# Five engines with stage lists of their own: a two-layer audio block on one Trainium2 core, rescheduled

## The chip, the cores and the metric

The kernel runs on one core of a Trainium2 chip. The core has five engines with queues of their own: PE (TensorE, matrix products), DVE (VectorE), ACT (ScalarE), POOL (GpSimd) and SP (SyncE, which here issues all DMAs). Each engine works through its queue in order and stops at a wait until a semaphore has reached a count. The metric is the device time of one launch in microseconds (us).

## The reference

The input `x` is 16 sequences of 250 steps with 256 features. Per sequence, with 251 steps after the first part:

```
h  = conv32(pad(x)) @ Wv.T @ Wo.T + biases                 # tok: a causal filter of 32 taps, one more step
h += attention(layernorm(h))                               # f: 16 heads of 16, causal, every 4th key dropped
h += quantised_ffn(layernorm(h))                           # ff: 256 -> 1024 -> 256, relu, 8-bit float
h += softmax(-sqrt(|q|^2 + |k|^2 - 2 q.k)) @ v  @ wo ...   # g: 16 heads of 16, distances, no mask
h += moe(layernorm(h))                                     # best of 8 gates, capacity 100 tokens per expert
```

Only the capacity count of the last line runs on from one sequence to the next.

## The kernel before

One *item* is one sequence, padded to 256 columns; its rows lie on 128 partitions in two halves. The work of an item is cut into some 100 *stages*: `tok_s`, `tok_h` (filter and projection), `f_y`, `f_t`, `f_qk`, `f_w` (norm, transpose, projections), `f_a0` to `f_a5` (scores of layer f for their row maxima), `f_m`, `f_r`, `f_b0` to `f_b7` (scores again, transposed, two heads each, and their exponentials), `f_v0` to `f_v3` (values), `f_n`, `f_u`, `f_o`, `f_z`, `f_t2` (division, transpose, output projection, second norm), `ff_a0` to `ff_a3`, `ff_b`, and the same for layer g, then `moe`, `route`, `count`. One stage can have instructions on several engines: PE computes into a PSUM bank, ACT or DVE reads it.

The queries and keys are split into a high and a low fp16 part. ACT writes the high part, DVE the rest, and SP stacks them by DMA as rows of `Q` and `K`, with more rows for the maxima (layer f) or the squared norms (layer g); a score is then one fp16 matmul per tile.

Layer g, per pair of heads `n`: `g_a{n}` scores, and DVE takes the minimum of every row (L1130). `g_m`, `g_near`: the roots of the minima, transposed, written to DRAM and read back by SP to all partitions as `nearb`. `g_b{n}`: the scores again, transposed; DVE clamps them from PSUM into a slot of `gpr` (L1142); ACT takes the logarithm in place (L688). `g_d{n}`: ACT takes exp(0.5 log), the distance (L691), and POOL subtracts `nearb` (L592). `g_e{n}`: ACT takes exp(-x) (L694). `g_v0` to `g_v3`: PE multiplies with the values (L769).

What sets the order is one list for all engines. `PARTS` gives each stage a lag of 0, 1 or 2 turns, `ORDER` (L79) the order within a turn, and a turn works on three items at once. Every engine's program is the same loop over `ORDER`, in which it emits its own instructions of each stage:

```python
TURNS = [*range(LAST), "loop", *range(B, B + LAST)]
def stages(turn):
    return [s for s in ORDER if turn == "loop" or 0 <= turn - PART[s] < B]
```

Two turns ahead of a hardware loop and two behind it are written out. PSUM has three groups of banks: three general ones, two pairs for scores, one for values. `Banks` deals the results of a turn out to the banks of a group in turn; PE waits before a result until the reader of the bank's last one has counted (`emptied`), and a reader waits for a count per bank (`filled`).

SP's queue follows `ORDER` too: `tok_s` (loads `xs`, L467), `g_near`, `f_qk` (one row of constants, then four stacking steps), `f_m` (the row of maxima into `f.Q`), `g_qk`, `g_sq`, `count` (two output DMAs, L511 and L514). POOL has `f_r`, `g_p`, `g_r` and the eight `g_d`. `normalise` (L1043 to L1050) is four small DVE steps after a pair of ACT instructions (L604, L606).

Of the kernel before, what the change touches and what calls it, by code (L numbers as in the profile page):

```python
# [66 lines left out]
PARTS = [  # L67
    ["tok_s", "tok_h", "f_y", "f_t", "f_qk", "f_w", "f_a0", "f_a1", "f_a2", "f_a3", "f_a4", "f_a5", "f_m",
     "f_r", "f_b0", "f_b1", "f_v0", "f_b2", "f_b3", "f_v1", "f_b4", "f_b5", "f_v2", "f_b6", "f_b7"],
    ["f_v3", "f_n", "f_u", "f_o", "f_z", "f_t2", "ff_a0", "ff_a1", "ff_a2", "ff_a3", "ff_b", "g_s", "g_y",  # L70
     "g_t", "g_qk", "g_w", "g_p", "g_sq", "g_r", "g_a0", "g_a1", "g_a2", "g_a3"],
# [7 lines left out]
ORDER = ["f_v3", "g_a4", "g_a5", "tok_s", "g_a6", "g_a7", "g_m", "tok_h", "g_near", "g_b0", "f_n", "g_d0",  # L79
# [3 lines left out]
         "f_a5", "g_e6", "ff_b", "g_e7", "g_v2", "g_s", "f_w", "g_y", "g_v3", "g_n", "g_t", "f_m", "g_u", "g_qk",  # L83
         "f_b0", "f_r", "f_b1", "g_p", "g_o", "g_w", "g_z", "f_b2", "f_b3", "f_v0", "g_sq", "g_t2", "f_b4",
         "moe", "f_b5", "route", "f_v1", "f_b6", "count", "f_b7", "f_v2", "g_a0", "g_a1", "g_r", "g_a2", "g_a3"]
assert sorted(ORDER) == sorted(PART)
LAST = len(PARTS) - 1

# [3 lines left out]
def stages(turn):  # L92

    return [s for s in ORDER if turn == "loop" or 0 <= turn - PART[s] < B]


def sequence(turn, stage, it):

    return Count(-PART[stage], 1, it) if turn == "loop" else Count(turn - PART[stage])

GENERAL = {"tok_s": 1, "tok_h": 1, "f_t": 1, "f_qk": 2, "f_w": 1, "f_m": 1, "f_n": 2, "f_u": 1, "f_o": 1,
           "f_t2": 1, "ff_a0": 1, "ff_a1": 1, "ff_a2": 1, "ff_a3": 1, "ff_b": 1,
           "g_t": 1, "g_qk": 2, "g_w": 1, "g_sq": 1, "g_near": 1, "g_n": 2, "g_u": 1, "g_o": 1, "g_t2": 1,
           "moe": 2, "count": 1}
SCORES = {**{f"f_a{n}": 1 for n in range(6)}, **{f"f_b{n}": 1 for n in range(8)},
          **{f"g_a{n}": 1 for n in range(8)}, **{f"g_b{n}": 1 for n in range(8)}}
# [33 lines left out]
class Banks:  # L142

    def __init__(self, tiles, full, uses):
        self.tiles, self.full, self.readers = tiles, full, {}
        self.place, self.users = {}, {}
        for turn in TURNS:
            users = self.users[turn] = [[] for _ in tiles]  # L150
# [1107 lines left out]
```

## Time and profile before

| | |
|---|---|
| median of 3 runs | 1306.47 us (1302.82 to 1308.28) |
| span of the profiled execution | 1301.2 us; the page gives no other time for it |
| instructions | 23901 |
| TensorE's mean granted clock | 0.940 of full speed |

The span runs from the first to the last instruction of one execution. An engine's busy time leaves out waits, semaphore and DMA-issuing instructions. The runs' times contain what lies around the span too.

### The profile page before, as it was taken

The page shows a single profiled execution, that of the slowest core. Times are in us where ns is not written, and L with a number is a line of the kernel's source. Part 1 is how long each engine was busy: PE and PEld are TensorE (multiplying, and loading weights), DVE is VectorE, ACT ScalarE, POOL GpSimd, SP SyncE. Part 2 cuts the span into 40 slices and gives each one's busy share as a digit, 9 for nine tenths or more (in the row PEclk, how much of TensorE's full clock was granted, in tenths as well). Part 3 has the DMA queues.
Part 4 walks back from the last instruction along what each step waited for, and adds up shares of the span by engine and source line. Part 5 has one row for each costly group of instructions (what it writes and reads, how often), then busy time and mean ns, then how long its engine had stood idle before and what let it go on. Part 6 is the DMA issues. An engine that isn't in the chain of part 4 may idle for free.

```text
span 1301.2 us, 23901 instructions
## 1 busy us (share of the span) xinstructions
PE 1044.6 (80%) x8284; PEld 775.9 (60%) x8284; DVE 819.6 (63%) x1679; ACT 740.2 (57%) x1265; POOL 364.7 (28%) x223
## 2 busy tenths in 40 slices
...
GB/s 142 84 29 28 47 36 43 43 41 57 30 64 28 50 24 41 57 41 57 25 64 30 53 24 41 57 37 62 25 49 32 39 51 41 57 32 35 30 37 8
DMA packets 51552, 57.60 MB, mean 44 GB/s; under 512 B 7698, under 2 KB 47180, under 8 KB 51532
## 3 DMA queue, kind: packets, MB, share of 16 engines
...
## 4 chain that ended last, share of the span: by engine, by line
PE 54%; DVE 17%; DMA 9%; issue 8%; ACT 8%; SPq 3%; DVEq 0%; ACTq 0%
PE bank L741 12%; PE bank L945 8%; PE bank L769 7%; DMA xs<-in_x 5%; DVE gpr L1142 4%; DVE g_ext L1130 3%; DMA f_K<-f_kl 3%; PE bank L749 3%; PE bank L967 3%; PE pair L848 2%; PE bank L957 2%; PE bank L787 2%; PE pair L887 2%; ACT gpr L691 2%; ACT gpr L688 1%
## 5 line engine op out<-in xcount | busy, mean ns | idle before, releaser
L592 POOL TENSOR_TENSOR gpr<-gpr,nearb 128x1024 f32<-128x1024 f32 x128 | 270.2, 2133 | 454.9 <-DMA nearb<-near_scratch 319.1
L1142 DVE TENSOR_SCALAR gpr<-pair 128x1024 f32<-128x1024 f32 x128 | 151.4, 1216 | 67.4 <-PE pair L900 54.2
L1130 DVE TENSOR_REDUCE g_ext<-pair 128x4 f32<-128x1004 f32 x128 | 145.2, 1196 | 51.9 <-PE pair L862 51.7
L945 PE MATMUL bank<-f_yt,w 128*128 128x256 f32 x512 | 140.0, 423 | 5.2 <-ACT f_yt L707 5.2
L688 ACT ACTIVATE gpr<-gpr 128x1024 f32<-128x1024 f32 x128 | 134.3, 1051 | 13.8 <-DVE gpr L1142 12.9
L691 ACT ACTIVATE gpr<-gpr 128x1024 f32<-128x1024 f32 x128 | 132.8, 1051 | 0.5
L694 ACT ACTIVATE gpr<-gpr 128x1024 f32<-128x1024 f32 x128 | 131.1, 1053 | 0.0
L677 ACT ACTIVATE fpr<-pair 128x768 f32<-128x768 f32 x128 | 98.4, 812 | 35.8 <-PE pair L890 35.3
L945 PEld LDWEIGHTS bank<-f_yt,w 128*128 128x128 f32 x512 | 102.3, 210 | 23.9 <-DVE f_kl L1096 8.4
L862 PE MATMUL pair<-g_K,g_Q 128*128 128x256 f16 x512 | 80.9, 295 | 28.9 <-DVE g_ext L1130 27.7
L1124 DVE TENSOR_REDUCE f_ext<-pair 128x4 f32<-128x1024 f32 x64 | 75.4, 1219 | 27.0 <-PE pair L849 27.0
L769 PE MATMUL bank<-gpr,g_V 128*32 128x256 f32 (+1 forms) x1024 | 73.0, 405 | 16.4 <-ACT gpr L694 6.5
L900 PE MATMUL pair<-g_Q,g_K 128*128 128x256 f16 x512 | 76.7, 279 | 9.0 <-DVE gpr L1142 8.4
L862 PEld LDWEIGHTS pair<-g_K,g_Q 128*128 128x128 f16 x512 | 47.0, 105 | 57.8 <-DVE g_ext L1130 43.6
L1096 DVE SCALAR_TENSOR_TENSOR g_ql<-bank,col,g_qh 128x256 f16<-128x256 f32 x32 | 14.0, 480 | 97.3 <-ACT sq L651 97.3
L887 PE MATMUL pair<-f_Q,f_K 128*128 128x256 f16 x256 | 70.5, 275 | 2.8 <-DMA f_Q<-nm 2.4
L582 POOL TENSOR_TENSOR sq<-g_kh,g_kl 128x512 f32<-128x512 f16 x16 | 18.5, 1156 | 184.0 <-DVE g_kl L1096 184.0
L1120 DVE TENSOR_REDUCE f_ext<-pair 128x8 f32<-128x1024 f32 x32 | 39.2, 1224 | 44.1 <-PE pair L843 44.1
L630 ACT ACTIVATE st_<-bank 128x512 f32<-128x512 f32 x16 | 9.6, 597 | 100.5 <-PE bank L790 100.5
L714 ACT ACTIVATE h<-bank,col 128x256 fp8e4<-128x256 f32 x128 | 51.7, 473 | 25.6 <-PE bank L945 24.8
L900 PEld LDWEIGHTS pair<-g_Q,g_K 128*128 128x128 f16 x512 | 45.6, 99 | 33.2 <-DVE gpr L1142 18.1
L682 ACT ACTIVATE f_pv<-bank 128x256 f32<-128x256 f32 x64 | 24.6, 384 | 62.5 <-PE bank L769 62.5
...
## 6 DMA issues: line engine op xcount, KB each, us to landing
...
```

Source lines behind the costliest of these rows:

```text
L592: po.tensor_tensor(t, t, nearb[:, h:h + 2, None, :].to_broadcast([P, 2, 2, TP]), ALU.subtract).then_inc(g_shift.sem, 1)
L677: ac.activation(fpr[:, h % NPF:h % NPF + 2, :], bank[:, :, 0:384], ACT.Exp, scale=HD ** -0.5).then_inc(sf.pr.sem, 1)
L688: ac.activation(slots, slots, ACT.Ln).then_inc(g_log.sem, 1)
L691: ac.activation(slots, slots, ACT.Exp, scale=0.5).then_inc(g_dist.sem, 1)
L694: ac.activation(slots, slots, ACT.Exp, scale=-1.0).then_inc(sg.pr.sem, 1)
L741: mm = pe.matmul(dst[:, n * TP:(n + 1) * TP], lhs[:, m, n * P:(n + 1) * P], rhs[:, m, :], start=(m == 0), stop=(m == 1))
L769: mm = pe.matmul(*args, start=(m == 0), stop=(m == 1), tile_position=(0, 32 * c), skip_group_check=True)
L862: mm = pe.matmul(bank[:, k, n * TP:(n + 1) * TP], g.Q[:, h, n * P:(n + 1) * P], g.K[:, h, :], start=True, stop=True)
L900: mm = pe.matmul(bank[:, k, n * TP:(n + 1) * TP], g.K[:, h, n * P:(n + 1) * P], g.Q[:, h, :], start=True, stop=True)
L945: mm = pe.matmul(bank[:, n * TP:(n + 1) * TP], w1[:, m, (2 * k + n) * P:(2 * k + n + 1) * P], f.yt2[:, m, :], start=(m == 0), stop=(m == 1))
L1130: ve.tensor_reduce(g.ext[:, :, h:h + 2].rearrange("p k h -> p h k"), bank[:].rearrange("p h (k t) -> p h k t", k=2)[:, :, :, 0:T], AX.X, A ...
L1142: ve.tensor_scalar(gpr[:, h % NPG:h % NPG + 2, :], bank[:], GUARD, None, ALU.max).then_inc(g_cl.sem, 1)
```

## The change

The one list goes; `PLAN` gives each engine its own list of stages with a lag of 0 to 3 turns, so that one stage can have another lag on another engine. There are three turns ahead of the loop and three behind it. `f_qk`, `g_qk`, `f_n`, `g_n` and `moe` are split into a stage per result; `tok_x`, `g_nb`, `out`, `f_ql` and so on are stages of SP's list, `g_sqq` one of ACT's.

A result's bank is fixed by its place in PE's list, and each kind of result has its own semaphore that counts results (`await_result`). Where an engine overwrites what another has read, it now waits for a later result of that reader (`await_read`), one item back.

In layer g, ACT takes the logarithm straight from PSUM into `gpr`; DVE's clamp is gone, and one DVE instruction per pair does maximum and subtraction in the place of POOL's. For that the two halves of a score tile are laid out by key half first, so that one row of `nearb` is repeated over them. In layer f the maxima leave out every fourth key, the rows of maxima lie at 96 (`LEAD`), and the first scores use the 96 rows ahead of them.

```diff
-PARTS = [ ["tok_s", "tok_h", ...], ["f_v3", "f_n", ...], ["g_a4", ...] ]
-ORDER = ["f_v3", "g_a4", "g_a5", "tok_s", "g_a6", "g_a7", "g_m", "tok_h", "g_near", "g_b0", "f_n", "g_d0", ...]
+PLAN = {
+    "sync": [("g_near", 3), ("g_nb", 3), ("f_q", 1), ("f_k", 1), ("f_ql", 1), ("f_kl", 1), ("f_m", 1),
+             ("tok_x", 0), ("g_q", 2), ("g_k", 2), ("g_ql", 2), ("g_kl", 2), ("g_sq", 2), ("out", 3)],
+    "gpsimd": [("f_r", 1), ("g_p", 1), ("g_r", 1)],
+    "scalar": [("f_b6", 2), ("f_v2", 2), ("f_b7", 2), ("g_b0", 3), ("f_v3", 2), ("g_b1", 3), ("tok_s", 1),
+               ("g_d0", 3), ("f_u", 2), ("g_d1", 3), ("tok_h", 1), ("g_m", 3), ("g_b2", 3), ("g_near", 3),
+               ("g_b3", 3), ("f_t", 1), ("f_o", 2), ("g_b4", 3), ("g_b5", 3), ("f_q", 1), ("f_t2", 2),
+               ("g_d2", 3), ("f_k", 1), ("g_d3", 3), ("g_d4", 3), ("g_d5", 3), ("ff_a0", 2), ("g_e0", 3),
+               ("g_e1", 3), ("ff_a1", 2), ("g_e2", 3), ("ff_a2", 2), ("ff_a3", 2), ("g_e3", 3), ("g_b6", 3),
+               ("g_v0", 3), ("g_d6", 3), ("g_e4", 3), ("g_e5", 3), ("g_v1", 3), ("g_b7", 3), ("g_d7", 3),
+               ("g_e6", 3), ("g_s", 2), ("g_v2", 3), ("g_e7", 3), ("g_v3", 3), ("g_t", 2), ("f_m", 1), ("g_q", 2),
+               ("g_sqq", 2), ("g_u", 3), ("g_k", 2), ("f_b0", 1), ("f_b1", 1), ("f_b2", 1), ("g_o", 3),
+               ("f_b3", 1), ("g_sq", 2), ("f_v0", 1), ("g_t2", 3), ("f_b4", 1), ("f_b5", 1), ("f_v1", 1),
+               ("route", 3)],
+    "tensor": [("g_a6", 3), ("tok_h", 1), ("f_u", 2), ("g_a7", 3), ("f_o", 2), ("g_b2", 3), ("g_b3", 3),
+               ("g_near", 3), ("f_t", 1), ("g_b4", 3), ("g_b5", 3), ("f_q", 1), ("f_t2", 2), ("f_k", 1),
+               ("g_b6", 3), ("ff_a0", 2), ("ff_a1", 2), ("ff_a2", 2), ("ff_a3", 2), ("g_v0", 3), ("f_a0", 1),
+               ("ff_b", 2), ("f_a1", 1), ("g_v1", 3), ("f_a2", 1), ("g_b7", 3), ("g_v2", 3), ("f_a3", 1),
+               ("f_w", 1), ("f_a4", 1), ("f_a5", 1), ("g_v3", 3), ("g_t", 2), ("f_m", 1), ("g_n0", 3),
+               ("g_n1", 3), ("g_q", 2), ("g_u", 3), ("f_b0", 1), ("g_k", 2), ("f_b1", 1), ("g_o", 3), ("f_b2", 1),
+               ("f_b3", 1), ("g_w", 2), ("g_sq", 2), ("f_v0", 1), ("g_t2", 3), ("f_b4", 1), ("f_b5", 1),
+               ("moe0", 3), ("moe1", 3), ("f_v1", 1), ("f_b6", 1), ("g_a0", 2), ("count", 3), ("g_a1", 2),
+               ("f_v2", 1), ("g_a2", 2), ("f_b7", 1), ("tok_s", 0), ("g_b0", 2), ("g_a3", 2), ("f_v3", 1),
+               ("g_a4", 2), ("f_n0", 1), ("g_b1", 2), ("f_n1", 1), ("g_a5", 2)],
+    "vector": [("g_a6", 3), ("tok_h", 1), ("g_a7", 3), ("g_m", 3), ("f_y", 1), ("f_o", 2), ("f_z", 2), ("f_q", 1),
+               ("f_k", 1), ("g_d0", 3), ("g_d1", 3), ("g_d2", 3), ("g_d3", 3), ("g_d4", 3), ("g_d5", 3),
+               ("f_a0", 1), ("ff_b", 2), ("f_a1", 1), ("g_d6", 3), ("f_a2", 1), ("g_s", 2), ("g_d7", 3),
+               ("f_a3", 1), ("g_y", 2), ("f_a4", 1), ("f_a5", 1), ("f_w", 1), ("g_n0", 3), ("g_n1", 3),
+               ("g_q", 2), ("g_k", 2), ("g_o", 3), ("g_z", 3), ("g_sq", 2), ("g_w", 2), ("moe0", 3), ("moe1", 3),
+               ("route", 3), ("g_a0", 2), ("g_a1", 2), ("g_a2", 2), ("count", 3), ("g_a3", 2), ("g_a4", 2),
+               ("f_n0", 1), ("f_n1", 1), ("g_a5", 2)],
+}
+LAST = max(lag for plan in PLAN.values() for _, lag in plan)
...
+        self.order = [s for s, _ in PLAN["tensor"] if s in results]
+        self.place = {s: n % len(tiles) for n, s in enumerate(self.order)}
...
+        def await_result(eng, stage, b):
+            sig, n = result(stage)
+            eng.wait_ge(sig.sem, sig.at(b, n))
+        def await_read(eng, stage, b):
+            sig, n = result(stage)
+            eng.wait_ge(sig.sem, sig.at(b.minus(1), n))
...
@@ scalar, g_b
-                        ac.wait_ge(g_cl.sem, g_cl.at(b, n2 + 1))
-                        ac.activation(slots, slots, ACT.Ln).then_inc(g_log.sem, 1)
+                        await_result(ac, stage, b)
+                        ac.activation(slots, sco.bank(stage)[:].rearrange("p k t -> p (k t)"), ACT.Ln).then_inc(g_log.sem, 1)
@@ gpsimd, g_d (gone)
-                    po.wait_ge(g_dist.sem, g_dist.at(b, n2 + 1))
-                    t = gpr[:, h % NPG:h % NPG + 2, :].rearrange("p h (k i) -> p h k i", k=2)
-                    po.tensor_tensor(t, t, nearb[:, h:h + 2, None, :].to_broadcast([P, 2, 2, TP]),
-                                     ALU.subtract).then_inc(g_shift.sem, 1)
@@ vector, g_d (new) and f_a
+                    ve.wait_ge(g_nb[n2 // 4].sem, g_nb[n2 // 4].at(b))
+                    ve.wait_ge(g_dist.sem, g_dist.at(b, n2 + 1))
+                    t = gpr[:, 2 * n2 % NPG:2 * n2 % NPG + 2, :]
+                    shift = nearb[:, 2 * n2:2 * n2 + 2, :].rearrange("p h t -> p (h t)")
+                    ve.scalar_tensor_tensor(t, t, CLOSEST, shift[:, None, :].to_broadcast([P, 2, 2 * TP]),
+                                            ALU.max, ALU.subtract).then_inc(g_shift.sem, 1)
-                        ve.tensor_reduce(f.ext[:, 0, h:h + 8], bank[:].rearrange("p c (h k) -> p (c h) k", h=4),
-                                         AX.X, ALU.max).then_inc(f_ext.sem, 1)
+                        ve.tensor_reduce(f.ext[:, 0, h:h + 8], bank.rearrange("p (a s c) -> p a s c", a=8, c=4)[:, :, :, 0:3],
+                                         AX.XY, ALU.max).then_inc(f_ext.sem, 1)
@@ vector, g_b (gone)
-                    ve.tensor_scalar(gpr[:, h % NPG:h % NPG + 2, :], bank[:], GUARD, None, ALU.max).then_inc(g_cl.sem, 1)
```

## Rows read from the trace of the kernel before

**Rows 1.** The page, its first part: busy time, share of span, instructions.
```profile
PE 1044.6 (80%) x8284; PEld 775.9 (60%) x8284; DVE 819.6 (63%) x1679; ACT 740.2 (57%) x1265; POOL 364.7 (28%) x223
```
**Rows 2.** Timeline of ACT: start, us, instruction, idle time before it in brackets.
```profile
143.30 0.60 ACT L630 ACTIVATE st_<-bank 128x512 f32<-128x512 f32 x1 [2.33 <-PE bank L790]
...
1104.06 0.60 ACT L630 ACTIVATE st_<-bank 128x512 f32<-128x512 f32 x1 [4.74 <-PE bank L790]
...
1244.60 0.23 ACT L663 ACTIVATE near<-g_ext 128x32 f32<-128x32 f32 x1 [12.01 <-DVE g_ext L1135]
```
**Rows 3.** Busy by stretch: PE, PEld, DVE, ACT, POOL, granted clock, DMA, GB/s.
```profile
453.00:525.00 72.00, 60.96 (x517) 45.74 (x516) 50.30 (x105) 45.56 (x80) 21.60 (x12) 1.00 0.24 42
```
**Rows 4.** The chain that ended last, in order of time: start, us, what.
```profile
676.70 2.01 DVE f_inverse L1043
...
727.04 5.12 DMA xs<-in_x
```
**Rows 5.** Groups of DVE's instructions by line and shape: busy us, mean ns, idle before.
```profile
L1142 DVE TENSOR_SCALAR gpr<-pair 128x1024 f32<-128x1024 f32 x128 | 151.4, 1216 | 67.4 <-PE pair L900 54.2 <-ACT g_pv L682 12.6
L1130 DVE TENSOR_REDUCE g_ext<-pair 128x4 f32<-128x1004 f32 x128 | 145.2, 1196 | 51.9 <-PE pair L862 51.7
L1124 DVE TENSOR_REDUCE f_ext<-pair 128x4 f32<-128x1024 f32 x64 | 75.4, 1219 | 27.0 <-PE pair L849 27.0
...
L1045 DVE SCALAR_TENSOR_TENSOR f_inverse<-f_mean_var,f_inverse 128x2 f32<-128x2 f32 x32 | 20.1, 628 | 1.1
...
L1208 DVE SCALAR_TENSOR_TENSOR res<-z,s_g,g_hb 128x256 f32<-128x256 f32 x32 | 14.1, 481 | 2.1
...
L1045 DVE SCALAR_TENSOR_TENSOR g_inverse<-g_mean_var,g_inverse 128x2 f32<-128x2 f32 x32 | 5.1, 160 | 1.1
```
**Rows 6.** POOL's largest group.
```profile
L592 POOL TENSOR_TENSOR gpr<-gpr,nearb 128x1024 f32<-128x1024 f32 x128 | 270.2, 2133 | 454.9 <-DMA nearb<-near_scratch 319.1 <-ACT gpr L691 135.8
```
**Rows 7.** Timeline of DVE in one turn.
```profile
649.37 0.16 DVE L1191 TENSOR_REDUCE s_sum<-r_ex 128x2 f32<-128x16 f32 x1
...
651.84 6.75 DVE L1130 TENSOR_REDUCE g_ext<-pair 128x4 f32<-128x1004 f32 x6
...
663.57 0.18 DVE L1135 TENSOR_SCALAR g_ext<-g_ext 128x32 f32<-128x32 f32 x1
...
669.79 0.73 DVE L1050 TENSOR_SCALAR f_y<-f_h,f_mean_var,f_inverse 128x256 f32<-128x256 f32 x2
...
674.09 0.69 DVE L1157 TENSOR_TENSOR f_hb<-bank,f_hb 128x512 f32<-128x512 f32 x1 [0.18 <-PE bank L741]
...
675.73 0.25 DVE L1035 BATCH_NORM_AGGREGATE f_mean_var<-f_stats 128x2 f32<-128x6 f32 x2 [0.16 <-DVE f_stats L1030]
```
**Rows 8.** Timeline of ACT in one turn, and the group of its copies of 512.
```profile
676.15 0.28 ACT L604 ACTIVATE f_inverse<-f_mean_var,epsc 128x2 f32<-128x2 f32 x1
...
692.98 2.47 ACT L714 ACTIVATE h<-bank,col 128x256 fp8e4<-128x256 f32 x6
...
696.29 2.00 ACT L694 ACTIVATE gpr<-gpr 128x1024 f32<-128x1024 f32 x2
...
L707 ACT ACTIVATE f_yt<-bank 128x512 f32<-128x512 f32 x16 | 9.6, 597 | 25.7 <-PE bank L749 25.7
```
**Rows 9.** Timeline of PE in the first turn: `f_m`, then the first `f_b`.
```profile
62.18 0.61 PE L875 MATMUL bank<-ident,f_ext 128*16 128x128 f32 x4
65.23 0.28 PE L887 MATMUL pair<-f_Q,f_K 128*128 128x256 f16 x1 [2.44 <-DMA f_Q<-nm]
```
**Rows 10.** Timeline of PE in one turn: `g_k`, third `f_b` (in two turns), `count`.
```profile
641.57 0.27 PE L887 MATMUL pair<-f_Q,f_K 128*128 128x256 f16 x1
...
649.63 0.17 PE L975 MATMUL bank<-oh,tri 128*128 128x8 bf16 x1
...
708.37 1.89 PE L741 MATMUL bank<-g_yt,wg_k 128*128 128x256 f32 x8
...
714.74 0.27 PE L887 MATMUL pair<-f_Q,f_K 128*128 128x256 f16 x1
```

More of the change, by code:

```diff
@@ L46 @@
 GUARD = 1e-12
+CLOSEST = 1e-6
+LEAD = 96
 ROWM = 3 * HD
@@ L51 @@
 NEG = -1e30
[L67 to L71, printed above, removed]
[3 rows of a table removed]
-     "moe", "route", "count"],
-]
-PART = {stage: k for k, part in enumerate(PARTS) for stage in part}
@@ L79 @@
-ORDER = ["f_v3", "g_a4", "g_a5", "tok_s", "g_a6", "g_a7", "g_m", "tok_h", "g_near", "g_b0", "f_n", "g_d0",
[3 rows of a table removed]
[L83 to L87, printed above, removed]
@@ L89 @@
-TURNS = [*range(LAST), "loop", *range(B, B + LAST)]
[L92 to L106, printed above, removed]
@@ new lines, with stages, sequence @@
+LAST = max(lag for plan in PLAN.values() for _, lag in plan)
+LAG = {eng: dict(plan) for eng, plan in PLAN.items()}
+TURNS = [*range(LAST), "loop", *range(B, B + LAST)]
+def stages(eng, turn):
+    return [s for s, lag in PLAN[eng] if turn == "loop" or 0 <= turn - lag < B]
+def sequence(eng, turn, stage, it):
+    return Count(-LAG[eng][stage], 1, it) if turn == "loop" else Count(turn - LAG[eng][stage])
+GENERAL = ["tok_s", "tok_h", "f_t", "f_q", "f_k", "f_w", "f_m", "f_n0", "f_n1", "f_u", "f_o", "f_t2", "ff_a0", "ff_a1",
+           "ff_a2", "ff_a3", "ff_b", "g_t", "g_q", "g_k", "g_w", "g_sq", "g_near", "g_n0", "g_n1", "g_u", "g_o", "g_t2",
+           "moe0", "moe1", "count"]
@@ L142 @@
 class Banks:
[L146 to L150, printed above, removed]
-            results = [(stage, k) for stage in stages(turn) for k in range(uses.get(stage, 0))]
-            for at, result in enumerate(results):
-                self.place[turn, result] = (at % len(tiles), len(users[at % len(tiles)]))
-                users[at % len(tiles)].append(result)
```

677 lines of the change are left out of this document (318 added, 359 removed), and 6 rows, old and new, of tables (ORDER, PARTS).

## The prediction

> **What bounds the kernel now.** I read the page's busy times first, then the marks of the turns, then the chain of waits, and only then the engines' own queues. No engine is full: PE is busy 80% of the span, DVE 63%, ACT 57% [rows 1]. From one ACT copy of `tok_s` to the next, item 2 to item 15, 960.8 us pass, 13 turns of 73.9 us [rows 2]. A turn in which TensorE's granted clock was 1.00 holds 61.0 us of PE in 72 us, 50.3 of DVE, 45.6 of ACT and 21.6 of POOL [rows 3]. So 12 us of a turn are waits, and the chain says which: in every turn the input `xs` lands 5.1 us after its issue with PE waiting, because its DMA stands in SP's queue behind the output of an earlier item; and a two-element instruction of the f normalisation takes 2 us [rows 4]. Its twin in the g layer takes 0.16 us, the f ones 0.63 on average [rows 5], and the slow ones lie where POOL runs its 2.13 us subtractions [rows 6]. The rest is one engine at a time: all queues follow one list, so each engine stops where the list's neighbour is late.
>
> The Trainium skill has a rule for the slow twin (SBUF — State Buffer, Who interferes with whom): a VectorE instruction with two SBUF inputs and a GpSimd instruction that reads SBUF shut each other out for a whole instruction. The two rows agree with it.
>
> **Part by part.** *Shift on DVE, POOL's part gone.* Before, 128 clamps on DVE (1.216 us, [rows 5]) and 128 subtractions on POOL (2.13, [rows 6]). After, the clamp is gone (ACT's logarithm reads PSUM), and 128 DVE instructions do maximum and subtraction. The trace has no such instruction of 1024 elements. Below: 1.22, the clamp with the same elements. Above: 1.92, four times the 0.481 of the same operation on 256 elements [rows 5]. I take 1.3, near the clamp, since the per-instruction part is paid once. DVE per turn: 8 x (1.3 - 1.2), about +1.
>
> *Maxima.* 96 maxima of 1024 elements, 1.22 us, read 768 in runs of three. By elements 0.95 (0.27 less, 1.6 per turn); from above 1.22, nothing saved. I take 0.95, because the reduces' times go by the elements named: 1.196 for 1004 elements in runs of 251, 1.219 for 1024 [rows 5].
>
> The Trainium skill speaks against this one (SBUF — State Buffer, Door 1): PSUM comes in lines of two fp32 values, and access that isn't contiguous pays. Three of four touch every line, so by that rule a maximum would stay at 1.22; no row here shows it. That would add about 1 us a turn to the sum below, 14 us in all.
>
> *Logarithm from PSUM.* ACT's 128 wide instructions of this kind stay, at 1.00 back to back from SBUF; a copy of 512 elements from PSUM takes 0.6 [rows 8]. From below 1.0, from above twice the copy, 1.2 (1.6 per turn); I take 1.0, as the row of the same width has it. The score bank is now held until ACT, not DVE, has read it; that is in the walk.
>
> *Signals, separate stages, waits.* Counts per result are the same number of semaphore events; 0. The rows for the lead (`LEAD`) save one small DMA of SP per turn that nobody waits for; 0. SP's list has the load of `xs` right after the row of maxima and ahead of the g layer's stacking, a third of a turn before PE wants it, so the 5.1 us leave the path. The added waits (`await_read`) are for readers that ended a turn earlier; 0.
>
> *The orders.* Here is the gain, and I get it by walking one turn through the five new lists with durations of the trace: each instruction starts when its engine is free, its inputs are there and its bank is read. The walk goes round once from `g_a0` to the next `g_a0`, and the chain through it is this:
> 1. DVE runs without a gap from `g_a0` to the statistics of `f_o`: eight minima (1.125 each, 9.0), `count` to its end (2.47), then `g_m`, `tok_h`, `f_n0`, `f_n1`, `f_y` (6.95 from the first's start to the last's end, less the two clamps between them, 4.5), and `f_o`'s add and statistics (1.9) [rows 7]: 17.9.
> 2. ACT runs without a gap from `f_o`'s scale to `g_d7`: 16 wide instructions at 1.00 with their overlap (16.0), 14 narrow ones of 256 elements (`ff_a`, `f_q`, `f_k`, two copies of values) at 0.41 (5.7), one scale pair (0.45), `f_t2` (0.6) [rows 8]: 22.8.
> 3. DVE: `g_d7` 1.3, three maxima 2.85, `g_y` 1.3 (three small ones some 0.2 apart and a pair of 0.73, [rows 5, 7]): 5.5.
> 4. `f_m` on PE to the first `f_b0`, with the row of maxima and its DMA between: 3.05, as the head shows where nothing else is in the way [rows 9].
> 5. PE without a gap from `f_b0` to `g_a0`: 6.37 for `g_k`, two `f_b`, `g_o`, `g_w`; then 8.06 from the third `f_b` to `count`, which the new list puts behind `g_a0`; and `g_a0` itself with its latency, 0.6 as for `f_m` [rows 9, 10]: 15.0.
>
> Sum 64.2, and 0.1 for each of five hand-overs: 64.7 us a turn against 73.9. Beside the chain: `near`'s DMA (covered by ten ACT instructions), the f stack's DMAs (PE's `ff_b`, right behind `f_a0`, is later than they are: it waits for ACT's last `ff_a`), POOL's squares (under `g_w`). POOL's `g_r` waits for the result of `count`, and `f_r`, which DVE's next `tok_h` wants, stands behind it: two adds, with less than POOL's 5.9 us a turn for all four of its stages [rows 1, 6], in a space of 6.
>
> **The sum.** 13 turns x 9.2 = 120 us. The next two turns took 140.5 together [rows 2]; the first is a full one, the second has no f front: 64.7, and 66 for the second (half of the 140.5 is 70; off that the 2 us stall of [rows 4] and the clamps that ACT waited for), so 10 less. The head is a chain of one and two items with idle engines and the end one of one item (56.6 us from the last `g_m`, [rows 2]): the maxima and the missing clamp give 3 there. Together 133. The profiled span is 1301.2 us; the page gives no other time for that execution. The median of the runs is 1306.5, 5.3 more, which I keep: 1301 - 133 + 5 = **1174 us**.
>
> **The rivals.** *PE is the bound.* If the hand-overs overlap better than in my walk, the floor is PE's 61 us: over some 14 turns (the 13 and most of the next two) 3.7 less each: 1122. For it: PE has 95% of my 64.7. Against: segments 1 to 4 leave PE waiting, and each is a queue with no gap. Chance 0.1.
>
> *DVE pays more than I say.* Shifts of 1.92 push `g_d5` back by 3.7 us and, past 2 of slack at `ff_b` and with `g_d6` and `g_d7`, the chain by 3; maxima of 1.22 add 1. A turn of 68.7, 14 x 4: 1230. *POOL and DVE in each other's way:* what POOL keeps is at most (364.7 - 270.2)/16 = 5.9 us a turn [rows 1, 6]; if each of its instructions held up a shift on the chain, 70.6 us a turn and 1257. For it: the slow f twin. Against: in my walk they run under the minima, `g_o` and `count`, and of the shifts only `g_d6` comes near `f_r`. Chance of the two 0.2, of which the second has 0.05. The Trainium skill's rule of the section named first (SBUF — State Buffer, Who interferes with whom) speaks for the second, now against the change: the shifts have two SBUF inputs too.
>
> *Slower.* The shift is dearer by far. Its place is DVE, six in a row ahead of `f_a0` and two more, with ACT's last exponentials and `f_m` behind. Each 1 us on it moves the chain by 8, after 2 of slack; from 2.7 us apiece the turn is back at 73.9, and at 3.1 it is 77 and the time some 1350. For it: POOL's own subtraction takes 2.13 us. Against: DVE's rows of 1024 elements stand at 1.22. Chance 0.05.
>
> *It doesn't do what it says.* Five lists that each wait for the others may lock into another phase than in my walk, with a wait at each turn's seam as large as the one for `xs`: about 73, 1295 to 1305. Chance 0.05.
>
> **How the numbers follow.** Forecast 0.6, with 1150 to 1200 for itself (a turn of 63 to 66.5). The range takes in half of the PE-bound case and the dear DVE: 1130 to 1240. About 0.5% (6.5 us) is what a measurement of this kernel can tell from no change. Faster: forecast 0.6, PE 0.1, dear DVE 0.2, a little of the last, 0.91; same 0.04; slower 0.05.
>
> **What would show it.** Right: marks of `tok_s` 64 to 66 us apart; no wait of PE for `xs`; no 2 us instructions in the f normalisation; DVE shifts at 1.3, maxima at 0.95; POOL busy under 100 us; PE over 88% of the span; ACT with no idle time between `f_o` and `g_d7`. Wrong: shifts over 1.9, DVE over 56 us a turn, or PE waiting over 3 us at one place in each turn, which would be a link that my walk doesn't have.

## The result and the profile after

The changed kernel takes 1141.13 us, the median of four runs (1140.19 to 1142.15); the kernel before took 1304.64 beside it (1301.74 to 1308.28). The ratio is 0.8736, with a 95% interval of 0.8706 to 0.8767. The forecast was 1174 us, in a range of 1130 to 1240. The profiled run of the changed kernel took 1142.15 us with a span of 1140.4, 1.75 more; the median of the runs lies 0.7 us above that span, where the forecast kept 5.

The page of the changed kernel, its busy times and the chain of waits (shares of the span by engine, then by line):

```profile
PE 1003.4 (88%) x8284; PEld 758.1 (66%) x8284; DVE 760.9 (67%) x1679; ACT 733.5 (64%) x1265; POOL 93.9 (8%) x95
...
PE 49%; DVE 16%; ACT 12%; issue 10%; DMA 9%; SPq 3%; ACTq 0%; DVEq 0%
PE bank L751 16%; DMA f_K<-f_kl 8%; PE bank L779 4%; DVE f_ext L1096 4%; PE pair L860 4%; ACT gpr L702 3%; DVE gpr L1125 3%; PE pair L881 3%; PE bank L950 3%; PE bank L909 2%; PE pair L894 2%; PE bank L942 2%; PE bank L760 2%; DVE g_ext L1113 2%; ACT gpr L705 2%
```

Against [rows 1], PE has as many instructions, is busy 41 us less, and fills 88% of the span. POOL has lost the shift and no engine is busy longer. PE's waits are 120 us shorter; that the same instructions keep it busy 41 us less is in part its granted clock, whose mean is 0.962 for 0.940.

The marks of the turns, as in [rows 2], from the timeline of ACT (start, us, instruction): the copies of `tok_s` of items 2 and 15, and the last `g_m`:

```profile
140.34 0.59 ACT L628 ACTIVATE st_<-bank 128x512 f32<-128x512 f32 x1
...
962.01 0.59 ACT L628 ACTIVATE st_<-bank 128x512 f32<-128x512 f32 x1
...
1088.32 0.23 ACT L670 ACTIVATE near<-g_ext 128x32 f32<-128x32 f32 x1 [2.23 <-DVE g_ext L1118]
```

Thirteen turns take 821.7 us, 63.2 each, where they took 960.8 [rows 2]: 139.1 less. The head is 3.0 shorter, the stretch to the last `g_m` 14.2 (126.3 against 140.5), the end 4.5 (52.1 against 56.6). These four are the whole difference of the spans, 160.8.

A stretch of the steady part, with the columns of [rows 3]:

```profile
460.00:520.00 60.00, 57.28 (x500) 43.82 (x499) 43.99 (x102) 44.20 (x78) 4.69 (x4) 1.00 0.28 53
```

PE is busy 95% of it at the full granted clock, 2.4 GHz. Behind the head nothing waits for `xs` any more. The groups that answer to [rows 5, 6 and 8] (line, engine, operation, shapes, count, then busy us, mean ns, idle time before):

```profile
L1125 DVE SCALAR_TENSOR_TENSOR gpr<-gpr,nearb 128x1024 f32<-128x1024 f32 x128 | 148.9, 1215 | 17.8 <-DMA nearb<-near_scratch 12.2 <-ACT gpr L705 5.6
L1096 DVE TENSOR_REDUCE f_ext<-pair 128x4 f32<-128x768 f32 x64 | 59.3, 950 | 2.9 <-PE pair L849 2.9
L1027 DVE SCALAR_TENSOR_TENSOR f_inverse<-f_mean_var,f_inverse 128x2 f32<-128x2 f32 x32 | 5.2, 161 | 1.1
L702 ACT ACTIVATE gpr<-pair 128x1024 f32<-128x1024 f32 x128 | 129.6, 1026 | 41.8 <-PE pair L894 41.1
```

The shift takes 1.215 us on DVE, what the clamp took. A maximum takes 0.95: by elements. The logarithm from PSUM takes 1.03. The f normalisation is at 0.16, and nothing of 2 us is left in it.

### The profile page after: what moved, and what is told of

Same layout as the page of the kernel before. It is cut to its first block, busy times and chain, and to the rows that moved or that the text cites. A ratio compares the mean times of both kernels' runs of the same rounds, so it can differ in the third digit from the quotient of the medians.

```text
span 1140.4 us, 23978 instructions
## 1 busy us (share of the span) xinstructions
PE 1003.4 (88%) x8284; PEld 758.1 (66%) x8284; DVE 760.9 (67%) x1679; ACT 733.5 (64%) x1265; POOL 93.9 (8%) x95
## 4 chain that ended last, share of the span: by engine, by line
PE 49%; DVE 16%; ACT 12%; issue 10%; DMA 9%; SPq 3%; ACTq 0%; DVEq 0%
PE bank L751 16%; DMA f_K<-f_kl 8%; PE bank L779 4%; DVE f_ext L1096 4%; PE pair L860 4%; ACT gpr L702 3%; DVE gpr L1125 3%; PE pair L881 3%; PE bank L950 3%; PE bank L909 2%; PE pair L894 2%; PE bank L942 2%; PE bank L760 2%; DVE g_ext L1113 2%; ACT gpr L705 2%
## 5 line engine op out<-in xcount | busy, mean ns | idle before, releaser
L1125 DVE SCALAR_TENSOR_TENSOR gpr<-gpr,nearb 128x1024 f32<-128x1024 f32 x128 | 148.9, 1215 | 17.8 <-DMA nearb<-near_scratch 12.2
L702 ACT ACTIVATE gpr<-pair 128x1024 f32<-128x1024 f32 x128 | 129.6, 1026 | 41.8 <-PE pair L894 41.1
L708 ACT ACTIVATE gpr<-gpr 128x1024 f32<-128x1024 f32 x128 | 133.8, 1082 | 2.2 <-DVE gpr L1125 1.8
L705 ACT ACTIVATE gpr<-gpr 128x1024 f32<-128x1024 f32 x128 | 132.7, 1065 | 0.5
L932 PE MATMUL bank<-f_yt,w 128*128 128x256 f32 x512 | 113.3, 379 | 0.3 <-ACT f_yt L628 0.3
L1096 DVE TENSOR_REDUCE f_ext<-pair 128x4 f32<-128x768 f32 x64 | 59.3, 950 | 2.9 <-PE pair L849 2.9
L779 PE MATMUL bank<-fpr,f_V 128*32 128x256 f32 (+1 forms) x1024 | 60.6, 331 | 0.0
L779 PEld LDWEIGHTS bank<-gpr,g_V 128*32 128x32 f32 (+1 forms) x1024 | 28.1, 112 | 46.1 <-issue 22.7
L842 PE MATMUL pair<-f_K,f_Q 96*128 96x128 f16 x256 | 34.8, 226 | 26.2 <-DMA f_K<-f_kl 18.5
L1092 DVE TENSOR_REDUCE f_ext<-pair 128x8 f32<-128x768 f32 x32 | 30.5, 955 | 40.3 <-PE pair L843 40.3
L882 PE MATMUL pair<-mask_k,identb 128*128 128x128 bf16 x256 | 56.7, 221 | 0.0
```

The lines of the kernel that those rows point to most:

```text
L702: ac.activation(slots, sco.bank(stage)[:].rearrange("p k t -> p (k t)"), ACT.Ln).then_inc(g_log.sem, 1)
L705: ac.activation(slots, slots, ACT.Exp, scale=0.5).then_inc(g_dist.sem, 1)
L708: ac.activation(slots, slots, ACT.Exp, scale=-1.0).then_inc(sg.pr.sem, 1)
L779: mm = pe.matmul(*args, start=(m == 0), stop=(m == 1), tile_position=(0, 32 * c), skip_group_check=True)
L932: mm = pe.matmul(gen.bank(stage)[:, n * TP:(n + 1) * TP], w1[:, m, (2 * k + n) * P:(2 * k + n + 1) * P], f.yt2[:, m, :], start=(m == 0), s ...
L1096: ve.tensor_reduce(f.ext[:, 1, h:h + 4], bank.rearrange("p (a s c) -> p a s c", a=4, c=4)[:, :, :, 0:3], AX.XY, ALU.max).then_inc(f_ext.se ...
```

## The experiments

All times are medians, ratios go by the kernel before on the same chip. The changed kernel stands at 0.8736 and 63.2 us a turn; a turn is counted in the profiled run, over the same 13 turns.

**Orders or arithmetic.** Three runs. The input loaded earlier, all else as before:

```diff
+    ["tok_x"],                                   # a part of its own: one turn ahead of tok_s
...
-         "g_t", "f_m", "g_u", ...
+         "g_t", "f_m", "tok_x", "g_u", ...
-                if stage == "tok_s":               # SP: load of xs
-                    sp.wait_ge(sf.h.sem, sf.h.before(b))
+                if stage == "tok_x":
+                    sp.wait_ge(s_sT.sem, s_sT.before(b))
```

> The kernel before, with one thing changed: the load of the input block stands in the sync queue right behind the row of maxima of the turn before, instead of at tok_s. Theory (the waits of the one common list are what costs, and this one stands on the chain): the 5.1 us go from each of 14 turns, a turn falls from 73.9 to about 69, the time from 1304 to about 1236 (1225 to 1255). Rival (another engine is late right behind it, so that the wait is only exchanged): under 1.5 us a turn, 1285 or more.

Measured: 1255.2 us, ratio 0.9654 (0.9623 to 0.9685), 70.3 us a turn. So 3.6 of the 5.1 us a turn are real, and taking this one wait out of the old list is worth 46 us, just above the range of 1225 to 1255. The theory holds in kind; 1.5 us a turn came back as other waits, which I didn't trace. A part of the 3.6 may be TensorE's clock, whose granted mean over the 13 turns rises from 0.97 to 0.99 (see "Where TensorE counts").

The new arithmetic in the old list:

```diff
+         ... "f_o", "g_x0", "g_e0", "g_x1", ...     # g_x: the shift, on VectorE
-                    ac.activation(slots, slots, ACT.Ln)
+                    ac.activation(slots, bank[:].rearrange("p k t -> p (k t)"), ACT.Ln)
-                    ve.tensor_scalar(gpr[...], bank[:], GUARD, None, ALU.max)
+                    ve.scalar_tensor_tensor(t, t, CLOSEST, shift[...], ALU.max, ALU.subtract)
-                    po.tensor_tensor(t, t, nearb[...], ALU.subtract)
```

> The kernel before with its one common list, but with the new arithmetic of the g layer: the logarithm reads the score bank, VectorE does maximum and subtraction in one operation (standing in the list just ahead of the exponential of the pair before), GpSimd keeps only its adds and squares, no clamp. Maxima still over all 1024. Theory (the orders bring the gain): the 2 us stall in the f normalisation goes, the input wait stays, VectorE waits for ScalarE at each shift: a turn of 70 to 74, 1250 to 1310. Rival (the arithmetic brings it, the orders little): a turn under 67, 1200 or less. Third, that VectorE's waits for ScalarE in the old list cost more than the clamps saved: over 1320.

Measured: 1356.5 us, ratio 1.0426 (1.0389 to 1.0464), 78.1 us a turn: slower than before, which was the third case. Two groups of this run, with the columns of the groups above:

```profile
L1139 DVE SCALAR_TENSOR_TENSOR gpr<-gpr,nearb 128x1024 f32<-128x1024 f32 x128 | 153.3, 1219 | 81.7 <-ACT gpr L687 73.8 <-DMA nearb<-near_scratch 7.9
...
L690 ACT ACTIVATE gpr<-gpr 128x1024 f32<-128x1024 f32 x128 | 134.7, 1058 | 48.3 <-DVE gpr L1139 48.3
```

Each shift costs what it costs in the changed kernel. But now DVE waits for ACT's distance (73.8 us in all) and ACT for DVE's shift (48.3): in one list the two engines stop for each other in turn, which POOL, with a queue of its own, had kept apart. TensorE's mean granted clock over the 13 turns is 0.95 here against 0.97 before, so a part of the loss may be the clock's: if every lost cycle counted, 0.05 of 1015 us less 0.03 of 961, some 20 to 25 us of the 54 by which these turns are longer (an estimate). The places of the shift in that list were my choice; another might lose less.

The new lists with the shift on POOL:

```diff
-    "gpsimd": [("f_r", 1), ("g_p", 1), ("g_r", 1)],
+    "gpsimd": [("g_d0", 3), ..., ("g_d7", 3), ("g_p", 2), ("g_r", 2), ("f_r", 1)],
-                    ve.scalar_tensor_tensor(t, t, CLOSEST, shift[...], ALU.max, ALU.subtract)
+                    po.tensor_tensor(t, t, shift[...], ALU.subtract)
```

> The changed kernel with its five lists, but the shift is a subtraction on GpSimd again (2.1 us each, 17 us a turn) and VectorE is without it; the lower bound of the distances is left out. Theory (the orders bring the gain, and GpSimd has room for 17 us beside 6): ScalarE needs the first shift some 4 us after its distance and the sixth when GpSimd has just done it, VectorE loses 1.2 us ahead of the last maxima: 1120 to 1150, no slower than the changed kernel's 1141. Rival (GpSimd's 2.1 us instructions hold up VectorE's normalisations, or the shifts come too late for ScalarE): over 3 us more a turn, 1185 or more.

Measured: 1149.9 us, ratio 0.8855 (0.8817 to 0.8893), 63.3 us a turn. The turn is that of the changed kernel, with 2.18 us on POOL for each shift. The whole is 9 us longer, so "no slower" was wrong. Together:

| list | g layer's clamp and shift | a turn | time |
|---|---|---|---|
| one | clamp on DVE, shift on POOL | 73.9 | 1304.6 |
| one, `xs` early | the same | 70.3 | 1255.2 |
| one | one operation on DVE | 78.1 | 1356.5 |
| five | shift on POOL, no clamp | 63.3 | 1149.9 |
| five | one operation on DVE | 63.2 | 1141.1 |

The orders bring most of the turn, as far as these runs show: none has the five lists with the clamp still on DVE, and the rows of the five lists also have the shorter maxima, worth 1.3 us a turn (`max_all`, below). In one list the new arithmetic costs 4 us a turn; in five, where the shift is done makes no difference to a turn, and 9 us to the whole, of which the profiled runs show 4 in the end, where one item is alone.

**What the chain is sensitive to.** A second operation ahead of each shift:

```diff
+                    ve.scalar_tensor_tensor(t, t, CLOSEST, shift[...], ALU.max, ALU.max).then_inc(g_twice.sem, 1)
+                    ve.wait_ge(g_twice.sem, g_twice.at(b, n2 + 1))
                     ve.scalar_tensor_tensor(t, t, CLOSEST, shift[...], ALU.max, ALU.subtract)
```

> The changed kernel with a second VectorE operation of 1.2 us ahead of each shift (maximum with the row that is subtracted afterwards, which changes nothing in the result), 9.7 us a turn more. Theory (the six shifts and the two late ones stand on the chain with some 2 us of slack): a turn grows by 7 to 8, the time by 100 to 115, to 1240 to 1260. Rival (TensorE is the bound and VectorE has room): under 3 us a turn, 1185 or less.

Measured: 1262.7 us, ratio 0.9712 (0.9681 to 0.9743), 71.0 us a turn. The extra operations take 156.8 us, 9.8 a turn, and the turn is 7.8 longer. The granted clock falls to 0.50 in nine of the 13 turns of this run. A turn without such a dip, with the columns of [rows 3]:

```profile
281.58:352.26 70.68, 60.95 (x517) 46.35 (x517) 56.67 (x113) 46.19 (x80) 4.71 (x4) 1.00 0.24 45
```

Its 70.7 us are 7.5 more than in the changed kernel, so the clock has 0.3 of the 7.8, and the slack is 2.3, near the 2 of the walk.

The maxima over all elements (`[:, :, :, 0:3]` becomes `[:, :, :, 0:4]`):

> The changed kernel with the six maxima of a turn over all 1024 elements. Theory: each is back at 1.22 us instead of 0.95, and of the six the three behind g_d7 and about one more stand on the chain: 0.8 to 1.1 us a turn, 1152 to 1157. Rival (VectorE waits anyway, so the shorter maxima bring nothing): 1139 to 1144.

Measured: 1159.1 us, ratio 0.8907 (0.8859 to 0.8954), 64.5 us a turn. DVE's group in this run:

```profile
L1096 DVE TENSOR_REDUCE f_ext<-pair 128x4 f32<-128x1024 f32 x64 | 76.5, 1217 | 2.6 <-PE pair L849 2.6
```

Six times 0.267 us are 1.6, and 1.3 of them reach the turn: as much as five of the six, more than I said, and the time is above the 1152 to 1157 that I gave.

Without one transfer of the f stack:

```diff
-             ("f_ql", 1), ("f_kl", 1), ("f_m", 1),
+             ("f_ql", 1), ("f_m", 1),
-        f_stack = signal("f_stack", 6, 16)
+        f_stack = signal("f_stack", 5, 16)
```

> The changed kernel without the transfer of the low part of f's keys to the stacked tile (its rows stay zero), the last of the six before f_a0. The chain of waits has it with 8% of the span, 6 us a turn. Theory (it ends only a little later than ScalarE's last hidden part, for which the matmuls behind f_a0 wait anyhow): at most 0.5 us a turn, 1133 to 1141. Rival (the chain's share is worth what it says): over 1.4 us a turn, 1120 or less.

Measured: 1133.9 us, ratio 0.8713 (0.8669 to 0.8756), 63.1 us a turn. A turn gains 0.15 us although the chain of the changed kernel puts 8% of the span on this transfer. Of the 9.3 us between the two profiled spans 6.9 are in the head and the end; the ratio's interval overlaps that of the changed kernel, so a gain in the whole is not shown. A chain names one of two paths that arrive almost together, and its share is not what the removal is worth.

**Where TensorE counts.** Two runs took work off PE in different stretches. The feed-forward block's first layer in bf16, 5 us a turn between `f_o` and `g_d7`:

```diff
+        w1b = sb("w1b", [P, 2, HID], BF16)
-                self.yt2 = sb(h + "_yt2", [P, 2, TP])
+                self.yt2 = sb(h + "_yt2", [P, 2, TP], BF16 if h == "f" else F32)
```

> The changed kernel with the first layer of the feed-forward block in bf16 (weights and the transposed input rounded to bf16), which takes 32 matmuls of a turn from 0.22 us to about a quarter, some 5 us a turn off TensorE, all of it in the stretch from the scale of f_o to g_d7. Theory (in that stretch ScalarE has no gap, TensorE stands beside it): under 0.8 us a turn, 1130 to 1141. Rival (TensorE, with 88% of the span, is the bound of the whole turn): 3 to 5 us a turn, 1070 to 1100.

The mask's matmuls left out of `f_b`, 28 of them between `f_b0` and `g_a0` (the expectation counts 24), some 0.055 us each in the changed kernel's timeline, 1.5 us:

```diff
-                        pe.matmul(o[:, 0:P], identb[:, :], mask_k[:, :], start=False, stop=True, ...)
-                        pe.matmul(o[:, TP:TP + P], identb[:, :], mask_k[:, :], start=False, stop=True, ...)
```

> The changed kernel without the causal mask's matmuls in the transposed scores (f_b), so the f layer's weights of dropped keys are not zero: 32 matmuls of 0.06 us less in a turn, 24 of them (1.4 us) in the stretch from f_b0 to g_a0. Theory (TensorE alone sets that stretch): 1.2 to 1.5 us a turn less over 14 to 15 turns, 1118 to 1126, more than the 5 us in the other stretch bring. Rival (the stretch is set by the g stack's transfers or by VectorE): under 0.4 us a turn, 1135 to 1141.

Measured: without the masks 1122.4 us, ratio 0.8611 (0.8567 to 0.8654), 62.0 us a turn, 1.2 less: there PE sets the time, as said. With bf16 1165.2 us, ratio 0.8941 (0.8891 to 0.8991), 64.9 us a turn: slower than the changed kernel, which neither side expected. The stretches of the bf16 kernel, with the columns of [rows 3]:

```profile
608.00:611.00 3.00, 0.61 (x4) 0.31 (x4) 3.00 (x4) 3.00 (x6) 0.00 (x0) 1.00 1.03 121
611.00:614.00 3.00, 1.61 (x16) 0.94 (x20) 3.00 (x4) 3.00 (x6) 0.00 (x0) 0.75 0.88 82
614.00:617.00 3.00, 1.94 (x22) 1.07 (x15) 1.16 (x2) 3.00 (x7) 0.00 (x0) 0.50 0.04 4
617.00:620.00 3.00, 3.00 (x23) 2.46 (x21) 0.96 (x1) 3.00 (x5) 0.00 (x0) 0.61 0.00 0
```

PE is done early and waits: busy 0.6 and 1.6 of 3 us while ACT and DVE are full. Then the granted clock falls to 0.50, 1.2 GHz, while `f_a` and `ff_b` have to run, on which DVE waits. To test this, the same bf16 matmuls four times over:

```diff
-                    for n in range(2):
+                    for n in [0, 0, 0, 0, 1, 1, 1, 1]:
```

> The kernel with the feed-forward block's first layer in bf16 (1165 us, where TensorE stood idle for some 5 us in four pieces at 608 to 616 and the granted clock then fell to 0.50 for 6 us of each turn), but each of these bf16 matmuls is done four times into the same bank, so that TensorE is as long busy there as with fp32. Three quarters of it are useless work. Theory (the 24 us came from the clock, which falls behind the idle time): the clock stays at 1.00 in the steady turns, a turn is 63 to 63.5 again, 1136 to 1146. Rival (it is the bf16 tile, the bank waits or ScalarE's copy): 1155 or more still.

Measured: 1141.8 us, ratio 0.8766 (0.8722 to 0.881), 63.1 us a turn. The same place in this kernel:

```profile
606.00:609.00 3.00, 3.00 (x38) 2.10 (x36) 2.25 (x4) 3.00 (x5) 0.00 (x0) 1.00 0.00 0
609.00:612.00 3.00, 2.64 (x36) 1.56 (x34) 3.00 (x5) 2.83 (x4) 0.00 (x0) 1.00 0.00 0
```

Useless work on PE makes the kernel 23 us faster, and the clock stays at 1.00. So the loss was the clock's; what 5 us less work would bring at full clock no run shows. The kernel before has the same dips. These are further rows of its trace, around the wait for `xs` and around one of the 2 us instructions of the f normalisation, then rows of its DVE and PE timelines at the second place:

```profile
729.00:732.00 3.00, 0.96 (x8) 0.38 (x5) 2.77 (x3) 0.25 (x1) 0.00 (x0) 1.00 0.12 43
732.00:735.00 3.00, 2.61 (x9) 2.22 (x10) 0.00 (x0) 0.00 (x0) 0.00 (x0) 0.59 0.00 0
753.00:756.00 3.00, 1.06 (x8) 0.78 (x8) 2.93 (x8) 1.26 (x4) 0.90 (x1) 1.00 0.37 92
756.00:759.00 3.00, 2.67 (x7) 2.15 (x7) 1.59 (x3) 3.00 (x4) 0.80 (x1) 0.57 1.16 118
```

```profile
751.87 2.05 DVE L1045 SCALAR_TENSOR_TENSOR f_inverse<-f_mean_var,f_inverse 128x2 f32<-128x2 f32 x1
```

```profile
754.94 0.66 PE L749 MATMUL bank<-ident,f_y 128*128 128x128 f32 x4 [1.99 <-DVE f_y L1050]
...
756.36 3.67 PE L945 MATMUL bank<-f_yt,w 128*128 128x256 f32 x8 [0.33 <-ACT f_yt L707]
...
761.86 1.89 PE L945 MATMUL bank<-f_yt,w 128*128 128x256 f32 x8
```

DVE's stall of 2 us becomes a wait of PE, and behind it the first eight matmuls of `ff_a` take 3.67 us, most of them at half the clock (0.57 is the mean of that stretch), where the next eight take 1.89. The kernel before over its 13 turns, then two of these turns, which both have the 2 us stall:

```profile
143.30:1104.06 960.76, 822.26 (x6723) 617.27 (x6722) 659.79 (x1353) 599.08 (x1028) 281.00 (x156) 0.97 0.23 43
440.74:513.55 72.81, 62.02 (x519) 46.67 (x518) 50.59 (x104) 45.95 (x79) 21.61 (x12) 0.99 0.24 44
513.55:587.94 74.39, 63.78 (x519) 47.74 (x518) 50.91 (x104) 46.17 (x80) 21.62 (x12) 0.96 0.24 43
```

The changed kernel over its 13 turns:

```profile
140.34:962.01 821.67, 786.14 (x6721) 602.02 (x6721) 611.83 (x1353) 592.92 (x1028) 61.06 (x52) 1.00 0.26 50
```

So a part of what the change brings is that PE has no wait behind which it loses its clock. At most, if every lost cycle of the kernel before were on the chain, that is 0.03 of 961 us, 29 of the 139. Its turns say less: the four of the 13 with a mean of 0.99 take 72.8 us, eight with both dips 74.0 to 74.9, and the 73.9 of all is 1.1 above the four, 14 us in 13 turns. Both are estimates.

**Attempts at a faster version.** GpSimd is 8% busy, so it sets the exponentials of the dropped keys to zero instead of PE's mask:

```diff
+                if stage.startswith("f_c"):                       # GpSimd, after ScalarE's exponential
+                    ...
+                        t = fpr[:, slot + k, :].rearrange("p (s c) -> p s c", s=3)[:, 0::2, :]
+                        ins = po.affine_select(out=t, in_=t, compare_op=ALU.is_ge, fill=0.0, base=0,
+                                               pattern=[[0, 2], [1, P]], channel_multiplier=-1)
```

> The changed kernel without the causal mask's matmuls in the transposed scores (f_b); instead GpSimd sets the exponentials of the dropped keys to zero, 16 selections of 256 elements a turn, between ScalarE's exponential and the product with the values. Theory (the TensorE time in the stretch from f_b0 to g_a0 counts in full, GpSimd has room, and the products with the values come late enough): as without the masks, 1118 to 1128. Rival (GpSimd's queue makes the values late, or its selections hold VectorE up as its 2 us subtractions did): no gain, 1138 or more.

Measured: 1147.2 us, ratio 0.88 (0.8755 to 0.8846), 63.8 us a turn: no gain. In every turn PE stands before `g_sq`:

```profile
635.06 0.84 PE L838 MATMUL bank<-sq,heads_of 128*32 128x256 f32 x6 [0.94 <-issue]
```

Its squares (`g_p`) stood behind the first selections in POOL's list. They were put ahead of them:

```diff
-               ("f_r", 1), ("f_c0", 1), ("f_c1", 1), ("g_p", 2), ("f_c2", 1), ...
+               ("f_r", 1), ("g_p", 2), ("f_c0", 1), ("f_c1", 1), ("f_c2", 1), ...
-               ("g_sq", 2), ("f_v0", 1), ("g_t2", 3), ("f_b4", 1), ("f_b5", 1),
+               ("g_sq", 2), ("f_b4", 1), ("f_v0", 1), ("g_t2", 3), ("f_b5", 1),
```

> GpSimd's selections in place of the causal mask's matmuls again, but with GpSimd's squares (g_p) ahead of the first selections, as in the run without a gain TensorE waited 0.94 us a turn for the squares that stood behind them; and TensorE has f_b4 ahead of f_v0, to be busy while the selections end. Theory (that wait took the gain): a turn of 62.0 to 62.6, 1122 to 1132, faster than the changed kernel. Rival (GpSimd's selections hold up VectorE's normalisation of g, 0.39 instead of 0.15 us for its first instruction, and that alone takes the gain): 63.3 or more, 1138 or more.

Measured: 1142.5 us, ratio 0.8772 (0.8746 to 0.8798), 63.3 us a turn: no gain either, though that wait is gone. DVE in this run, while POOL makes eight selections from 631.01 to 634.03:

```profile
631.54 0.24 DVE L1036 SCALAR_TENSOR_TENSOR g_inverse<-g_inverse 128x2 f32<-128x2 f32 x1 [0.68 <-ACT g_inverse L628]
631.82 0.33 DVE L1038 SCALAR_TENSOR_TENSOR g_inverse<-g_mean_var,g_inverse 128x2 f32<-128x2 f32 x1
632.18 0.32 DVE L1040 SCALAR_TENSOR_TENSOR g_inverse<-g_inverse 128x2 f32<-128x2 f32 x1
632.54 0.87 DVE L1043 TENSOR_SCALAR g_y<-g_hb,g_mean_var,g_inverse 128x256 f32<-128x256 f32 x2
```

The same in the changed kernel, then the selections on POOL and PE's wait behind them in this run:

```profile
629.92 0.16 DVE L1025 SCALAR_TENSOR_TENSOR g_inverse<-g_inverse 128x2 f32<-128x2 f32 x1 [0.68 <-ACT g_inverse L616]
...
630.51 0.73 DVE L1032 TENSOR_SCALAR g_y<-g_hb,g_mean_var,g_inverse 128x256 f32<-128x256 f32 x2
```

```profile
631.01 3.02 POOL L606 TENSOR_SCALAR_AFFINE_SELECT fpr<-fpr 128x256 f32<-128x256 f32 x8
```

```profile
634.93 2.05 PE L961 MATMUL bank<-weg,g_yt 128*128 128x264 f32 x8 [0.42 <-ACT g_yt L640]
```

The four take 0.16, 0.16, 0.16 and 0.73 us in the changed kernel, so `g_z` is some 0.55 us longer, and PE waits 0.42 for the copy behind it. The Trainium skill's rule (SBUF — State Buffer, Who interferes with whom) is that a VectorE instruction with two SBUF inputs contends with a GpSimd one that reads SBUF. The first three rows agree with it: they have two SBUF inputs and are 0.08 to 0.17 us longer. Why the last is longer, and what took the rest of the 1.2 us, is not settled.

Another order at the seam of the turn, in which SP also sends the high parts of the norms without waiting for the low ones:

```diff
-  PE:  g_k, f_b1, g_o, f_b2, f_b3, g_w, g_sq, f_v0, g_t2, f_b4, f_b5, moe0, moe1, f_v1, f_b6, g_a0, count, g_a1
+  PE:  g_k, g_o, f_b1, f_b2, f_b3, f_v0, g_sq, f_b4, g_t2, g_w, f_b5, moe0, moe1, g_a0, g_a1, f_v1, count, f_b6
-  DVE: moe1, route, g_a0, g_a1
+  DVE: moe1, g_a0, route, g_a1
```

> The changed kernel with another order at the seam of the turn: TensorE has g_o ahead of f_b1, g_sq ahead of g_w, g_a0 and g_a1 ahead of f_v1, count and f_b6, VectorE has the first minima ahead of route, and the transfers of the norms' high parts don't wait for the low parts. Theory (TensorE without a gap sets the stretch to g_a0, and what is moved behind g_a0 finds room under VectorE's minima): 0.6 to 1.4 us a turn, 1121 to 1133. Rival (TensorE is so full, 57.5 of 60 us, that what is put behind comes back later in the turn): within 0.3 us a turn, 1137 to 1146.

Measured: 1158.0 us, ratio 0.8873 (0.8823 to 0.8924), 64.4 us a turn: slower. PE now waits for `route`, which I had put behind a minimum on DVE, a wait of 1.07 us in every turn that neither theory had:

```profile
644.19 0.18 PE L958 MATMUL bank<-oh,tri 128*128 128x8 bf16 x1 [1.07 <-DVE oh L1168]
```

None of these three beats the changed kernel. Of the kernels further up, `f_b_unmasked` is faster, and it leaves out the causal mask's matmuls; `no_kl`, whose gain the ratios don't show clear of the noise, leaves out the low part of f's keys.

## Why the prediction was right

The walk's five segments, read from one turn of the changed kernel (timelines of DVE, ACT and PE; in brackets the idle time before):

```profile
574.09 3.61 DVE L1113 TENSOR_REDUCE g_ext<-pair 128x4 f32<-128x1004 f32 x3 [0.27 <-PE pair L860]
...
591.52 0.25 DVE L1017 BATCH_NORM_AGGREGATE f_mean_var<-f_stats 128x2 f32<-128x6 f32 x2 [0.16 <-DVE f_stats L1012]
...
613.59 1.19 DVE L1125 SCALAR_TENSOR_TENSOR gpr<-gpr,nearb 128x1024 f32<-128x1024 f32 x1
...
616.79 1.81 DVE L1096 TENSOR_REDUCE f_ext<-pair 128x4 f32<-128x768 f32 x2
...
637.30 3.61 DVE L1113 TENSOR_REDUCE g_ext<-pair 128x4 f32<-128x1004 f32 x3 [0.27 <-PE pair L860]
```

```profile
591.90 0.28 ACT L614 ACTIVATE f_inverse<-f_mean_var,epsc 128x2 f32<-128x2 f32 x1
...
604.23 1.59 ACT L724 ACTIVATE h<-bank,col 128x256 fp8e4<-128x256 f32 x4
...
611.31 1.02 ACT L702 ACTIVATE gpr<-pair 128x1024 f32<-128x1024 f32 x1 [0.25 <-PE pair L894]
612.37 1.06 ACT L705 ACTIVATE gpr<-gpr 128x1024 f32<-128x1024 f32 x1
```

```profile
618.66 0.61 PE L871 MATMUL bank<-ident,f_ext 128*16 128x128 f32 x4 [0.16 <-DVE f_ext L1096]
619.42 1.07 PE L909 MATMUL bank<-ident,g_pv 128*128 128x128 f32 x8
620.32 1.89 PE L751 MATMUL bank<-g_yt,wg_q 128*128 128x256 f32 x8
622.05 0.60 PE L760 MATMUL bank<-ident,g_o 128*128 128x128 f32 x4
622.49 0.27 PE L881 MATMUL pair<-f_Q,f_K 128*128 128x256 f16 x1
...
636.66 0.60 PE L860 MATMUL pair<-g_K,g_Q 128*128 128x256 f16 x4
```

| segment | said | measured |
|---|---|---|
| 1. DVE, `g_a0` to the statistics of `f_o` | 17.9 | 17.7 (574.09 to 591.77) |
| 2. ACT, `f_o`'s scale to `g_d7` | 22.8 | 21.5 (591.90 to 613.43) |
| 3. DVE, `g_d7` to the last maximum | 5.5 | 5.0 (613.59 to 618.60) |
| 4. `f_m` to `f_b0` | 3.05 | 3.8 (618.66 to 622.49) |
| 5. PE, `f_b0` to DVE's next `g_a0` | 15.0 | 14.8 (622.49 to 637.30) |
| hand-overs | 0.5 | 0.35 |
| turn | 64.7 | 63.2 |

The chain of the walk is there, engine by engine, ACT with 0.25 us idle in its 21.5. Of the signs two were missed narrowly: the marks are 63.2 us apart, not 64 to 66, and PE fills 88.0% of the span, not over 88. The errors of the walk:

- *Segment 2* is 1.3 too long, most of the excess of the walk, and segment 3 is 0.5 too long mostly for the same reason: the prices run to an instruction's end, and the next one starts before it. From start to start the 16 wide instructions take 0.96 us each, not 1.00, and the 14 narrow ones 0.36, not 0.41.
- *Segment 4* was wrong in its cause. The row's DMA is not what ends: PE has `g_n`, `g_q` and `g_u` in its list ahead of `f_b0` and comes to it without a gap. That the segment is 0.8 longer than said hides a part of what the others are shorter, by luck.
- *The f stack's DMAs* I put beside the chain, because `ff_b` would be later. They tie. The end of the first of these rows, 605.39, and that of ACT's last `ff_a`, 605.82, are 0.4 us apart:

```profile
599.34 6.05 DMA f_K<-f_kl
605.43 0.23 PE L842 MATMUL pair<-f_K,f_Q 96*128 96x128 f16 x1 [0.73 <-DMA f_K<-f_kl]
```

- *The shift* (1.3 taken, 1.215 measured), *the maxima* (0.95 and 0.95) and *the logarithm* (1.0 and 1.03) were sized right. What the Trainium skill says of PSUM lines (SBUF — State Buffer, Door 1) it says of matmuls; carried over to these maxima of VectorE it is not borne out: 768 of 1024 elements in runs of three take 0.95 us, and 1.22 when all are read.
- *`xs` and the 2 us stall* went as said. That PE loses its clock behind such a wait was not in the forecast as a term; the walk has it without a price, as its durations come from a turn at 1.00.

The 33 us between 1174 and 1141 are mis-sized terms, all in the same direction: 19 in the 13 turns (139 for 120), 4 in the next two, 4.5 in head and end (7.5 for 3), and 5 for the offset between the profiled span and the median, which is 0.7 in this kernel. The turn lies in the 63 to 66.5 that the forecast gave itself; the time does not lie in its 1150 to 1200, only in the wider range that the rivals were given.

Of the rivals, *PE as the bound* was half right. PE is full from `f_b0` to `g_a0`, where 1.5 us less work brought 1.2, and has company between `f_o` and `g_d7`, where 5 us less brought only a lower clock. *The dearer DVE* fell with the measured prices; `shift_twice` shows that its sensitivity, 8 us a turn per us less 2 of slack, was about right (7.5 for 9.8 at full clock). *POOL and DVE in each other's way* didn't come in the changed kernel, but does when POOL gets work beside the g normalisation. *Slower* fell: a shift takes 1.2 us, not 2.7. In one list, though, the new arithmetic is slower by 4% at that price.
